# A fused attention and expert block: lows and casts reordered, values scaled before the output product, one residual added in PSUM

### Which function is being tuned?

```python
x = x + tanh(g_xattn) * cross_attention(layernorm(x), ctx)      # softmax(q k^T / sqrt(32)) v Wo + bo
x = x + tanh(g_ffn) * experts(layernorm(x))                     # two rounds, weights shared by the rounds
# a round: top-2 of 6 experts (up, gate, silu, down) plus two shared units,
# residual, then an RMS norm with a weight of that round
```

### What was edited?

Six edits, all in the first third of the span. On VectorE `keys_low` goes ahead of block 1's `context_low_a`. On ScalarE the order of the weight casts changes: two, not one, ahead of tile 1's probabilities, two more behind them, then one, and two ahead of `values_high(1)`. On GpSimd six weight lows, not five, stand ahead of the norm's roots. The values are scaled by tanh(g)/sum where they leave PSUM, so the residual needs no scale; the column that carries the bias holds tanh(g) in place of the sum. For tile 1 TensorE adds x into the output's PSUM by a product with the identity, for tile 0 VectorE still adds it. The warm matmuls around tile 1's output go from 3 and 19 to 1 and 12.

```diff
-BEFORE_NORM = 5
+BEFORE_NORM = 6
...
+        tsum = sb("tsum", [P, TILES])
...
-            sets_high(0, 1)
+            sets_high(0, 2)
             probs_high(1, 0)
             probs_high(1, 1)
             values_high(0)
             probs_high(1, 2)
             probs_high(1, 3)
+            sets_high(2, 4)
             act.wait_ge(wvo_sum, 1)
             nc.scalar.copy(wvo_hi[:], ps[:, VO_BANK, :].rearrange("p (c n) -> p c n", c=C)).then_inc(wvo_act, 1)
-            sets_high(1, 3)
+            sets_high(4, 5)
...
-            sets_high(3, 5)
+            sets_high(5, 7)
             values_high(1)
-            sets_high(5, 11)
+            sets_high(7, 11)
...
             context_low_b(0)
-            context_low_a(1)
             keys_low(A, slice(0, P), A_LO)
             keys_low(E, slice(0, ONE_LO + 1), E)
+            context_low_a(1)
             context_low_b(1)
...
-                if t == 0:
-                    dve.wait_ge(zeroed, 6)
-                nc.vector.tensor_scalar(weight_sum(t), rsum[:, one], rsum2[:, one], None, ALU.add).then_inc(sum_done, 1)
+                nc.vector.tensor_scalar(tsum[:, one], rsum[:, one], rsum2[:, one], None, ALU.add).then_inc(sum_done, 1)
...
+            def gate_column():
+                dve.wait_ge(zeroed, 6)
+                dve.wait_ge(tanh_done, 1)
+                nc.vector.tensor_copy(u32[:, :, SUM_COL:SUM_COL + 1], tanh_g[:, 0:1].unsqueeze(1).broadcast_to([P, TILES, 1])).then_inc(gate_set, 1)
+
             def values(t):
                 dve.wait_ge(u_mm, t + 1)
-                nc.vector.tensor_copy(u_low[:, t, 0:DC], ps[:, U_BANK[t], DC:2 * DC]).then_inc(u_part, 1)
+                dve.wait_ge(gate_done, t + 1)
+                nc.vector.tensor_scalar(u_low[:, t, 0:DC], ps[:, U_BANK[t], DC:2 * DC], scale_out[:, t:t + 1], None,
+                                        ALU.mult).then_inc(u_part, 1)
                 dve.wait_ge(u_part, t + 1)
-                nc.vector.tensor_tensor(u32[:, t, 0:DC], ps[:, U_BANK[t], 0:DC], u_low[:, t, 0:DC], ALU.add).then_inc(u_dve, 1)
+                nc.vector.scalar_tensor_tensor(out=u32[:, t, 0:DC], in0=ps[:, U_BANK[t], 0:DC], scalar=scale_out[:, t:t + 1],
+                                               in1=u_low[:, t, 0:DC], op0=ALU.mult, op1=ALU.add).then_inc(u_dve, 1)
...
             def residual(t):
                 dve.wait_ge(o_mm, t + 1)
-                dve.wait_ge(gate_done, t + 1)
-                nc.vector.scalar_tensor_tensor(out=attended(t), in0=attended(t), scalar=scale_out[:, t:t + 1],
-                                               in1=x_in[:, t, :], op0=ALU.mult, op1=ALU.add).then_inc(o_x2, 1)
-                dve.wait_ge(o_x2, t + 1)
+                if t == 0:
+                    nc.vector.tensor_tensor(attended(t), attended(t), x_in[:, t, :], ALU.add).then_inc(o_x2, 1)
+                    dve.wait_ge(o_x2, 1)
                 nc.vector.bn_stats(bn6[:, 1, t, :], attended(t)).then_inc(ln_st, 1)
...
             total(0)
+            inverse(0)
+            gate_column()
             values(0)
...
-            inverse(0)
             dve.wait_ge(wvo_act, 1)
...
+            def add_input(t):
+                pe.wait_ge(u_dve, 1)
+                nc.tensor.matmul(attended(t), ident[:], x_in[:, t, :], start=True, stop=False)
...
-                passes(attended(t), with_stationary_high(terms), start=True)
+                passes(attended(t), with_stationary_high(terms), start=(t == 0))
...
             value_transposes(1)
-            keep_warm(WARM_GAP, SCORE[1][1])
+            add_input(1)
+            keep_warm(1, SCORE[1][1])
             attention_out(1)
-            keep_warm(WARM_NORM + WARM_GAP, SCORE[1][1])
+            keep_warm(WARM_NORM - 4, SCORE[1][1])
             input_transposes(0, 0)
```

More of the change, by code:

```diff
@@ L309, in build @@
         t_mm, t_act, t_dve = (sem(n) for n in ("t_mm", "t_act", "t_dve"))
-        sum_done, inv_done, gate_done, u_part, u_mm, u_dve, uT_mm, uT_act, uT_dve, o_mm, o_x2, x2_kept = (sem(n) for n in (
-            "sum_done", "inv_done", "gate_done", "u_part", "u_mm", "u_dve", "uT_mm", "uT_act", "uT_dve", "o_mm", "o_x2", "x2_kept"))
+        sum_done, inv_done, gate_done, gate_set, u_part, u_mm, u_dve, uT_mm, uT_act, uT_dve, o_mm, o_x2, x2_kept = (sem(n) for n in (
+            "sum_done", "inv_done", "gate_done", "gate_set", "u_part", "u_mm", "u_dve", "uT_mm", "uT_act", "uT_dve", "o_mm", "o_x2", "x2_kept"))
         xT_mm, xs_act, xs_dve = (sem(n) for n in ("xT_mm", "xs_act", "xs_dve"))
@@ L741, in probs_low @@
                                         ALU.subtract).then_inc(t_dve, 1)
-            def weight_sum(t):
-                return u32[:, t, SUM_COL:SUM_COL + 1]
             def total(t):
@@ L757, in inverse @@
                 dve.wait_ge(sum_done, t + 1)
-                nc.vector.reciprocal(rinv[:, one], weight_sum(t)).then_inc(inv_done, 1)
+                nc.vector.reciprocal(rinv[:, one], tsum[:, one]).then_inc(inv_done, 1)
                 dve.wait_ge(inv_done, t + 1)
@@ L1138, in value_transposes @@
                     pe.wait_ge(t_dve, 2)
+                    pe.wait_ge(gate_set, 1)
                 for c in range(C):
```

### What did one profiled run look like?

How to read it: one execution, slowest core, us unless ns; L and a number is a source line. 1 busy time by engine, 2 the same in 40 slices (tenths; PEclk the granted TensorE clock), 3 DMA queues, 4 the chain that set the end, 5 groups by cost and what they waited for, 6 DMA issues and landing times.

```text
span 116.0 us, 2322 instructions; the slowest of 8 cores (114.6 to 116.0 us)
## 1 busy us (share of the span) xinstructions
PE 108.2 (93%) x811; PEld 103.5 (89%) x811; DVE 84.2 (73%) x216; ACT 70.4 (61%) x157; POOL 47.9 (41%) x61
## 2 busy tenths in 40 slices
PE   5999799899999999999999999999999999999940
PEld 5877599899989999999999999969999999999930
DVE  0345999837778539969885889754896988588892
ACT  4216963997599777987766665323574754544530
POOL 7442509994198999997404307300000000000220
PEclk9999999999999999999999999999999999999999
DMA  2999998999999200000000000000000000000002
GB/s 70 218 228 245 311 302 193 214 270 299 317 338 364 89 3 0 0 0 6 0 0 0 0 6 0 0 3 0 6 0 0 0 0 6 0 3 0 0 0 90
DMA packets 7413, 10.38 MB, mean 90 GB/s; under 512 B 1109, under 2 KB 3818, under 8 KB 7402
## 3 DMA queue, kind: packets, MB, share of 16 engines
q1 hardware_dynamic: 7258, 10.23, 30.6%
q10 hardware_dynamic: 144, 0.02, 0.1%
HBM read 9.98 MB, written 0.26 MB: 88 GB/s over the span
## 4 chain that ended last, share of the span: by engine, by line
PE 68%; DVE 13%; DMA 7%; ACT 6%; issue 3%; SPq 1%; POOLq 1%; POOL 0%; ACTq 0%; DVEq 0%
PE ps L999 51%; DMA y_raw<-ctxT 7%; PE ps L1126 4%; PE ps L1019 4%; PE ps L1113 3%; PE ps L1130 2%; DVE yk L698 2%; DVE yk L693 2%; DVE bmax L726 2%; PE ps L1071 1%; ACT prob L544 1%; ACT sg L611 1%; PE ps L1269 1%; DVE acc L944 1%; DVE ps L856 1%
## 5 line engine op out<-in xcount | busy, mean ns | idle before, releaser
L474 POOL TENSOR_TENSOR w_lo<-w_raw,w_hi 128x512 fp32r<-128x512 f32 x22 | 27.9, 1298 | 15.7 <-ACT w_hi L518 15.6
L844 DVE SCALAR_TENSOR_TENSOR h_lo<-ps,colp,h_hi 128x256 fp32r<-128x256 f32 x32 | 14.0, 479 | 8.9 <-ACT h_hi L603 8.9
L611 ACT ACTIVATE sg<-ps,colp 128x256 f32<-128x256 f32 x32 | 13.5, 472 | 7.2 <-PE ps L999 7.1
L603 ACT ACTIVATE h_hi<-ps,colp 128x256 fp32r<-128x256 f32 x32 | 13.5, 473 | 7.1 <-PE ps L999 6.7
L999 PE MATMUL ps<-h_hi,w_hi 128*128 128x256 f32 x64 | 16.9, 287 | 0.1
L999 PE MATMUL ps<-xT_hi,w_hi 128*128 128x256 f32 x64 | 17.0, 288 | 0.0
L999 PE MATMUL ps<-xT_hi,w_lo 128*128 128x256 f32 x64 | 16.7, 282 | 0.0
L999 PE MATMUL ps<-h_hi,w_lo 128*128 128x256 f32 x64 | 16.5, 280 | 0.0
L494 POOL TENSOR_TENSOR a_lo<-aa,a_hi 128x256 fp32r<-128x256 f32 x2 | 1.5, 740 | 33.5 <-ACT a_hi L622 33.4
L999 PE MATMUL ps<-w_hi,a_hi 128*128 128x256 f32 x56 | 14.5, 280 | 0.0
L999 PE MATMUL ps<-w_lo,a_hi 128*128 128x256 f32 x56 | 14.4, 280 | 0.0
(11 more groups left out here) (153 smaller groups left out, 242.9 us busy)
## 6 DMA issues: line engine op xcount, KB each, us to landing
w_raw<-w_ffn SPq DMA_DIRECT2D x22, 256.0 KB, 9.4
wa<-w_att SPq DMA_DIRECT2D x3, 256.0 KB, 6.3
y_raw<-ctxT SPq DMA_DIRECT2D x3, 200.0 KB, 7.7
yn_raw<-ctx SPq DMA_DIRECT2D x1, 576.0 KB, 7.4
yn_raw<-ctx SPq DMA_DIRECT2D x1, 384.0 KB, 8.2
wa<-w_att SPq DMA_DIRECT2D x1, 320.0 KB, 6.9
y_raw<-ctxB SPq DMA_DIRECT2D x3, 100.0 KB, 7.4
yn_raw<-ctx SPq DMA_DIRECT2D x1, 288.0 KB, 7.6
```

What stands on the lines that cost most here:

```text
L474: nc.gpsimd.tensor_tensor(w_lo[s][:, mat(m)], w_raw[s][:, mat(m)], f(w_hi[s][:, mat(m)]), ALU.subtract).then_inc(w_split_lo[s], 1)
L603: nc.scalar.activation(h_hi[:, n % 2, c, :], ps[:, H_BANKS[n % 3], c * TOK:c * TOK + TOK], ACT.Identity, bias=colp[:, BU + C * k + c:BU + ...
L611: nc.scalar.activation(sg[:, n % 2, c, :], ps[:, G_BANKS[n % 2], c * TOK:c * TOK + TOK], ACT.Silu, bias=colp[:, BG + C * k + c:BG + C * k ...
L844: nc.vector.scalar_tensor_tensor(out=h_lo[:, n % 2, c, :], in0=ps[:, H_BANKS[n % 3], c * TOK:c * TOK + TOK], scalar=colp[:, BU + C * k + c ...
```

### How long did it take before?

| | before |
|---|---|
| median of 3 runs (range) | 118.19 us (117.9 to 118.37) |
| the profiled execution: its time, the span of its slowest core | 117.81 us, 116.0 us |
| spans of the 8 cores | 114.6 to 116.0 us |
| PE busy | 108.2 us (93%) |
| DVE busy | 84.2 us (73%) |
| ACT busy | 70.4 us (61%) |
| POOL busy | 47.9 us (41%) |
| granted TensorE clock, mean of each core | 0.990 to 0.999 |

### Did it help?

The kernel now needs 0.78% less time.

| | before | after |
|---|---|---|
| median | 118.19 us (13 runs) | 117.16 us (13 runs) |
| ratio of the times, 95% interval | | 0.9922 (0.9897 to 0.9948) |
| the profiled execution: its time, the span of its slowest core | 117.81 us, 116.0 us | 116.83 us, 115.0 us |
| spans of the 8 cores | 114.6 to 116.0 us | 114.4 to 115.0 us |
| granted TensorE clock, mean of each core | 0.990 to 0.999 | 0.990 to 0.997 |

The account below looks back on a forecast made before the run. A VectorE chain, not the matmuls, was taken to set the pace in two stretches of the first 40 us; 0.45 + 0.55 = 1.0 us off 118.19 us gave 117.2 us, range 116.7 to 117.9.

Parts of the forecast that it names:

- 0.45 us ahead of the softmax: First stretch, VectorE chain from 11.06 us to tile 0's exponentials at 19.28 us: reordered lows gain 0.45 us, not 0.86 us.
- 0.55 us behind the attention: Second stretch, norm ahead of the experts: tile 1's norm ends about 0.4 us earlier, first expert product starts about 0.55 us earlier.
- The key low without its wait: Ahead of the softmax: block 1's key low runs after the GpSimd copy, taking 0.57 us instead of 1.11 us.
- VectorE earlier by 0.45 us: Ahead of the softmax: VectorE about 0.45 us earlier; the shift goes on whole, as TensorE is busy to 33.3 us.
- Residual out, scaling in: Norm ahead of the experts: x in PSUM removes tile 1's VectorE residual and gap, 0.52 us; scaling values costs perhaps 0.1 us.
- Tile 1's input sets the first product: Ahead of the experts: tile 1's transposed input, now the later one, feeds the first expert product, which starts about 0.55 us earlier.
- what lets tile 0 follow: Behind the attention output: with seven warm matmuls fewer, tile 0's transposes can follow the earlier norm; no separate size given.
- It did not come out slower: Whole kernel: the forecast gave slower a chance of 0.06, within 0.5% 0.2, faster by over 0.5% 0.74.

### Why was the forecast borne out, and where its steps missed?

The forecast was 117.2 us, from 0.45 us ahead of the softmax and 0.55 us behind the attention. The time fell from 118.19 to 117.16 us (ratio 0.9922, interval 0.9897 to 0.9948).

**The main cause.** The first expert product starts 0.97 us earlier in the profile after (38.63 against 39.60 us), and the span is 1.0 us shorter. About half of it, 0.49 us, is the stretch from tile 1's values to the first expert product: 6.33 us before and 5.84 us after, on every core. This half is shown: taking tile 1's residual off VectorE brings tile 1's transposed input forward, and the cut of the warm matmuls lets tile 0's keep up. The other part is the order of the lows ahead of the softmax. In the mean of the eight cores' spans it is worth 0.26 us when made alone on the kernel before (115.23 against 115.49 us) and 0.38 us when undone alone (115.08 against 114.70 us), both clear of zero. In the time of the slowest core its size is not settled closer than 0.3 to 0.7 us.

**The key low without its wait: right on every core of the profile after, not in general.** The forecast said that block 1's key low, 1.11 us beside a GpSimd cast, would take its plain 0.57 us behind the two query-side lows. After the change it took 0.56 us on all 8 cores. In the four other profiles with the new order it was slow, 0.68 to 1.08 us, on 9 of 32 cores, where a GpSimd cast still ran beside it. Its tie to the cast shows in the ends: in the eight profiles this low was slow on 27 of 64 cores, and on every one of them it ended 0.42 to 0.44 us after the GpSimd cast (13.01 against 12.58 us on one core with the order undone). The query-side lows, which read PSUM and one tile in SBUF, took 0.74 to 0.85 us for two, beside the same kind of cast as without it. On three cores of two profiles with the old order the key low started 0.11 to 0.31 us ahead of the cast and kept its 0.58 us. On one core of the kernel after it came 0.13 us behind the recorded start of the cast and still kept its 0.56 us, while the cast took 1.40 us, against 1.04 to 1.20 us on the other seven. So by the recorded starts the one that starts first is not always the one that keeps its time.

**VectorE earlier by 0.45 us: this step held on some cores only.** The forecast had VectorE set the pace up to the first exponential. From the end of the lows of the context's block 0 to that exponential the kernels with the old order took 7.39 us (mean of 24 cores in three profiles). With the new order it is 6.98 us on the 18 of 40 cores where VectorE went on to the query-side lows at once. The new first operation waits for ScalarE's cast of the query side, and where the context comes early VectorE now stands idle; on such a core of the kernel after:

```profile
11.52 0.85 DVE L712 TENSOR_TENSOR zt<-ps,zt 128x256 fp32r<-128x256 f32 x2 [0.87 <-ACT zt L530]
```

The key low used to fill that gap. The other 22 cores took 7.44 us and gained nothing. The slowest core of the profile after is one of them, for another reason: its block 1 came late to GpSimd, VectorE waited 0.75 us for that cast, and the stretch took 7.75 us, where the slowest core before took 7.36 us:

```profile
13.28 0.57 DVE L700 TENSOR_TENSOR yk<-y_raw,yk 64x400 fp32r<-64x400 f32 x1 [0.75 <-POOL yk L440]
```

The latest first exponential still moved from 19.28 to 18.80 us, because block 0's lows were done at 11.05 us on that core and at 11.92 us on the one before. That this 0.48 us is so near the forecast 0.45 us is luck. On a core with nearly the same arrival as the slowest before (11.82 us) the stretch took 6.81 us, and there the step held.

**Residual out, scaling in: right.** Taking tile 1's residual from VectorE was to save 0.52 us and the scaling to cost 0.1 us. The two scaled operations took 0.42 us each where the plain ones took 0.36 us, and from the start of tile 1's low values to its norm VectorE needs 37.13 - 32.79 = 4.34 us instead of 4.74 us: the 0.4 us that were forecast.

**Tile 1's input sets the first product: right, and the term 0.06 us too large.** The forecast had the later transposed input, tile 1's, hold the expert product, and took 0.55 us from it. Before the change tile 0's list held it: warm matmuls, transposes, cast, low, router's product. After the change the product starts 0.05 to 0.06 us behind the end of tile 1's cast on every core. That cast ends 0.41 us earlier after tile 1's values than before (5.78 against 6.19 us), and the product follows it by 0.06 instead of 0.14 us, together 0.49 us. The two tiles are nearly level, with tile 0's list about 0.05 us ahead. Taking tile 1's residual away helped tile 0 too, because VectorE's list has tile 1's variance ahead of tile 0's norm.

**The three edits of the tail are one.** The forecast named the cut of the warm matmuls as what lets tile 0 follow, but gave the edits no prices of their own. With the residual back on VectorE the tail is 6.31 us, with 19 warm matmuls 6.46 us, with the old casts 6.05 us; and the cut of the warm matmuls alone, on the kernel before, gives 6.24 us of 6.33. Undone one by one they cost 0.47, 0.62 and 0.21 us, together 1.3 us where the whole is 0.49 us: in the kernel before the warm matmuls ended at 38.22 us and tile 0's norm at 37.81 us, and after it is 37.02 and 36.92 us. Two lists ending so close together, the residual or the seven matmuls put back alone cost nearly the whole gain or more than it.

**It did not come out slower.** The forecast gave that a chance of 0.06. With seven warm matmuls fewer the mean granted clock stayed at 0.990 or more on all cores of the profile, and the first expert product took 1.59 us, where it took 1.54 us before. With the cut of the seven alone, on the kernel before, the mean granted clock was 0.989 to 0.997 and the ratio 1.0013 (0.9989 to 1.0037).

**The sum.** The time came out at the forecast. In the mean of the eight cores' spans the change is worth 0.8 us (114.70 us, against 115.49 us of the kernel before in two other sets of runs). Of it 0.49 us are the tail, so the term ahead of the softmax is about 0.3 us and not 0.45 us. With tile 1's residual or the old casts put back, the same sum leaves only about 0.1 us for it, so its size stays open within these bounds.

### What carries over to other kernels?

When two engines reach the same point nearly together, shorten both lists in one change: here the cut of the warm matmuls alone was worth 0.09 us of the tail, all but the residual together 0.02 us, and the whole 0.49 us. Filler matmuls count as work on the list once what the next step waits for comes earlier, so cut them with it: seven put back cost 0.62 us. See in the trace which operations a GpSimd cast beside them makes longer, and put those behind it: here the key low, with both inputs in SBUF, took up to 1.25 us beside the cast instead of 0.57 us, and the two query-side lows, with one input each in PSUM, no more than the 0.85 us that they also took without it. Judge a gain ahead of the softmax on cores whose data came at the same time, or on the mean of all cores, since the slowest core of one profile and that of the next differ in it. Where a chain view names the instruction ahead on the same engine, look at the other waits of the step as well.

### What did the hardware show that was not expected?

The first exponential starts at times up to 1.45 us apart on the cores of one profile (17.83 to 19.28 us before), more than the whole change is worth, and the end of block 0's lows, which follows the arrival of the context, lies as far apart (10.48 to 11.92 us). A tail measured between two events of one core repeats to 0.03 us, where the ratio of the times over ten or so runs has an interval of 0.2 to 0.4% either way.

On the slowest core of the run with the order undone, four of the first query matmuls took 2.04 us, where the slowest core of the kernel after needed 1.10 us (its eight cores 1.10 to 1.62 us). On the slowest core of the run with the order alone they took 2.04 us too. With the order undone they also started 0.74 us later, behind a later input. VectorE then stood idle for 0.47 us until the query side was cast, and the first exponential came at 19.56 us. The timeline of TensorE on that core, and then in the kernel after:

```profile
7.04 2.04 PE L1053 MATMUL ps<-xn_t,wa 128*128 128x256 f32 x4
```

```profile
6.30 1.10 PE L1053 MATMUL ps<-xn_t,wa 128*128 128x256 f32 x4 [0.32 <-DVE xn_t L685]
```

The granted clock of that stretch is listed as 1.00, so the profile does not tell why.
